# First layer: one row-maximum instruction over two neighbouring banks of scores

### Which function is being tuned?

```python
def _L0_attn_ref(x, Wq, Wk, Wv, Wo):          # H, G, HD = 32, 8, 8
    q = apply_rope((x @ Wq).reshape(b, t, H, HD).transpose(0, 2, 1, 3))
    k = apply_rope((x @ Wk).reshape(b, t, G, HD).transpose(0, 2, 1, 3))
    v = (x @ Wv).reshape(b, t, G, HD).transpose(0, 2, 1, 3)
    k, v = jnp.repeat(k, H // G, axis=1), jnp.repeat(v, H // G, axis=1)
    scores = jnp.einsum('bhqd,bhkd->bhqk', q, k)
    scores = jnp.where(causal, -jnp.inf, scores)
    attn = softmax(scores / jnp.sqrt(HD), axis=-1)
    ctx = jnp.einsum('bhqk,bhkd->bhqd', attn, v)
    return swapaxes(ctx, -2, -1).reshape(b, t, D) @ Wo

xn = _layernorm(x)
x = x + _L0_attn_ref(xn, ...) * _silu(_L0_ffn_ref(xn, ...))
xn = _layernorm(x)
return x + _L1_attn_ref(xn, ...) * _silu(_L1_ffn_ref(xn, ...))
```

### Which lines change?

Banks 0 to 3 become one PSUM tensor, `ring`, of four banks. One reduction now reads two neighbouring banks (1024 elements per partition) and writes 8 maxima (u = 0) or 4 (u = 1 with 2); there are 12 per batch in place of 24. The fills are put in the order u0 of one `hj`, u0 of the next, u1 and u2 of the first, u1 and u2 of the next, so that each pair has one shape. TensorE signals once per pair, after its second fill, and before the first fill of a pair it waits for the reduction of the pair before the last one. On VectorE the reduction stands at the tick of the pair's second fill; at that of the first there is nothing.

```diff
-        m["bank"] = [ctx.enter_context(nc.psum_tensor(f"bank{i}", [P, 512], F32)) for i in range(8)]
+        m["ring"] = ctx.enter_context(nc.psum_tensor("ring", [P, 4 * 512], F32))
+        m["bank"] = [m["ring"][:, i * 512:(i + 1) * 512] for i in range(4)]
+        m["bank"] += [ctx.enter_context(nc.psum_tensor(f"bank{i}", [P, 512], F32)) for i in range(4, 8)]
...
+    ROW_PAIRS = ROW_FILLS // 2
+    ROW_ORDER = [f for hj in range(0, HJ, 2) for f in ((hj, 0), (hj + 1, 0), (hj, 1), (hj, 2), (hj + 1, 1), (hj + 1, 2))]
...
                     for f in range(ROW_FILLS):
-                        hj, u = f // 3, f % 3
-                        if f >= 4:
-                            pe.wait_ge(s["row_max"], 1 + ROW_FILLS * b + f - 3)
+                        hj, u = ROW_ORDER[f]
+                        if f >= 4 and f % 2 == 0:
+                            pe.wait_ge(s["row_max"], 1 + ROW_PAIRS * b + f // 2 - 1)
                         o = RING[f % 4]
...
-                        ins.then_inc(s["row_scores"], 1)
-                        yield
-                    pe.wait_ge(s["row_max"], 1 + ROW_FILLS * b + ROW_FILLS)
+                        if f % 2 == 1:
+                            ins.then_inc(s["row_scores"], 1)
+                        yield
+                    pe.wait_ge(s["row_max"], 1 + ROW_PAIRS * b + ROW_PAIRS)
...
+                    heads = nmax[:].rearrange("p i (h g j) -> p i h g j", h=2, g=4)
                     for f in range(ROW_FILLS):
-                        hj, u = f // 3, f % 3
+                        if f % 2 == 0:
+                            yield
+                            continue
+                        hj, u = ROW_ORDER[f - 1]
                         h, j = hj // 4, hj % 4
-                        o = RING[f % 4]
-                        dve.wait_ge(s["row_scores"], 1 + ROW_FILLS * b + f + 1)
-                        heads = nmax[:].rearrange("p i (h g j) -> p i h g j", h=2, g=4)
+                        o = m["ring"][:, 1024 * (f // 2 % 2):1024 * (f // 2 % 2) + 1024]
+                        dve.wait_ge(s["row_scores"], 1 + ROW_PAIRS * b + f // 2 + 1)
                         if u == 0:
-                            dst, src = heads[:, 0, h, :, j], o[:].rearrange("p (g t) -> p g t", g=4)
+                            dst = heads[:, 0, h, :, j:j + 2].rearrange("p g j -> p j g")
+                            src = o.rearrange("p (j g t) -> p j g t", j=2, g=4)
                         else:
-                            dst, src = heads[:, 1, h, 2 * u - 2:2 * u, j], o[:].rearrange("p (g t) -> p g t", g=2)
+                            dst, src = heads[:, 1, h, :, j], o.rearrange("p (g t) -> p g t", g=4)
                         V.tensor_reduce(dst, src, AX.X, ALU.max, negate=True).then_inc(s["row_max"], 1)
                         yield
```

### Where does the old version spend its time?

How to read it: one execution, slowest core, us unless ns; L and a number is a source line. 1 busy time by engine, 2 the same in 40 slices (tenths; PEclk the granted TensorE clock), 3 DMA queues, 4 the chain that set the end, 5 groups by cost and what they waited for, 6 DMA issues and landing times. The chain is left out here.

```text
span 1200.4 us, 18520 instructions
## 1 busy us (share of the span) xinstructions
PE 1004.4 (84%) x5139; PEld 638.4 (53%) x5140; DVE 666.0 (55%) x1726; ACT 441.6 (37%) x953; POOL 267.3 (22%) x410
## 2 busy tenths in 40 slices
PE   2553579989989989989989988739999999899997
PEld 2431235545545545545555555317766677676675
DVE  5447028348258248248258257147677686775862
ACT  2210323533533533633633533304433443434433
POOL 2077512112112112112121120441120210202000
PEclk9986689999999999999999999959999999999999
DMA  4198001111011111111011110420110110101000
GB/s 153 36 247 196 3 23 41 37 45 44 28 44 44 37 35 47 33 44 44 27 44 44 36 44 28 144 76 10 44 45 9 53 31 23 45 9 53 10 10 10
DMA packets 37374, 59.18 MB, mean 49 GB/s; under 512 B 8835, under 2 KB 31442, under 8 KB 36834
## 3 DMA queue, kind: packets, MB, share of 16 engines
q1 hardware_dynamic: 26626, 35.75, 10.3%
q0 software_dynamic: 9664, 22.04, 6.7%
q10 hardware_dynamic: 1056, 1.05, 0.3%
HBM read 41.24 MB, written 16.98 MB: 49 GB/s over the span
## 5 line engine op out<-in xcount | busy, mean ns | idle before, releaser
L726 PE MATMUL bank<-large,expert_work 128*128 x316 | 149.0, 594 | 0.0
L792 ACT ACTIVATE shared<-bank 128x512 f32<-128x512 f32 x192 | 111.6, 598 | 93.1 <-PE bank L669 57.3
L1004 DVE TENSOR_SCALAR expert_work<-bank 128x256 f32<-128x256 f32 x79 | 33.6, 425 | 201.2 <-PE bank L726 198.2
L967 DVE TENSOR_REDUCE nmax<-bank 128x2 f32<-128x512 f32 (+1 forms) x192 | 119.6, 683 | 1.8 <-PE bank L617 1.7
L509 POOL COPY rows_no<-block_tokens 128x1 uint32 (+1 forms) x79 | 18.1, 229 | 429.4 <-PE bank L708 407.3
L828 ACT ACTIVATE expert_work<-expert_work 128x256 f32<-128x256 f32 x79 | 33.0, 417 | 192.3 <-DVE expert_work L1004 192.3
L667 PE MATMUL bank<-qT,kT 128*128 128x512 f32 x128 | 64.7, 505 | 34.6 <-DMA shift<-nmaxT 31.0
L1348 PE MATMUL bank<-xnT,large 128*128 128x256 f32 (+1 forms) x384 | 92.9, 381 | 0.0
L513 POOL DMA_INDIRECT rows_in<-normed_rows,rows_no x79 | 81.5, 1031 | 23.3 <-issue 20.4
L746 PE MATMUL bank<-w,expert_work 128*128 x316 | 83.1, 386 | 0.0
L726 PEld LDWEIGHTS bank<-large,expert_work 128*128 128x128 f32 x316 | 57.5, 190 | 42.4 <-issue 39.4
(11 more groups left out here) (244 smaller groups left out, 2112.1 us busy)
## 6 DMA issues: line engine op xcount, KB each, us to landing
expert_rows<-expert_work SPq DMA_DIRECT2D x79, 128.0 KB, 1.8
large<-in_w SPq DMA_DIRECT2D x2, 4096.0 KB, 29.0
w<-in_w SPq DMA_DIRECT2D x2, 2048.0 KB, 33.5
attention_rows<-s_sb SPq DMA_DIRECT2D x9, 256.0 KB, 2.2
large<-attention_rows SPq DMA_DIRECT2D x9, 256.0 KB
normed_rows<-t_r SPq DMA_DIRECT2D x8, 256.0 KB, 2.2
out_x<-dout SPq DMA_DIRECT2D x8, 256.0 KB, 2.2
shift<-nmaxT SPq DMA_DIRECT2D x96, 6.0 KB
```

What stands on the lines that cost most here:

```text
L726: ins = pe.matmul(HB[:], rowsT[:, c * P:(c + 1) * P], w1[:, c, bass.ds(e * 2 * I, 2 * I)], start=False, stop=(c == KC - 1))
L792: act.activation(dst, S[f % 2][:], ACT.Exp, scale=float(HD0) ** -0.5).then_inc(s["probs"], 1)
L967: V.tensor_reduce(dst, src, AX.X, ALU.max, negate=True).then_inc(s["row_max"], 1)
```

### How fast was the old version?

| | us |
|---|---|
| time before, median of 3 (1200.53 to 1201.57) | 1201.27 |
| the profiled execution's own time | 1202.21 |
| its span | 1200.4 |
| TensorE matmuls busy | 1004.4 (84%) |
| VectorE busy | 666.0 (55%) |
| ScalarE busy | 441.6 (37%) |

### What was predicted before the run?

It took VectorE and in-order TensorE as both near their limit in the middle batches. Added hand-over waits of +1.45 us less 0.6 saved gave about +0.85 us per batch, +6 us over seven batches: 1207 us, range 1199 to 1214.

### Faster or slower?

New time over old: 1.0081, so slower.

The changed kernel takes 1211.03 us (median of 6, 1207.94 to 1215.08) against 1201.42 us (median of 6, 1194.17 to 1204.33) before: the ratio is 1.0081, with a 95% interval of 1.0049 to 1.0114. It is slower by 0.8%, and the interval leaves no change out. The profiled execution after took 1215.08 us, span 1213.3.

A forecast was written before the change was run, and what follows sets the result against it.

The forecast's parts named there:

- merging saves only a fixed cost: VectorE's row maxima: a 1024-element reduction takes about 1.21 us against 1.20 for two, saving 0.07 us per pair, 0.8 per batch.
- the saving is only partly on the path: Middle batches: the 0.8 us saved counts only where TensorE waits for VectorE, so 0.6 us per batch comes back.
- TensorE gets banks back later: Row fills in middle batches: a fill waits for both banks of a pair; +0.45, +0.15 and +0.35 us per batch.
- three places: Fills delayed by paired banks: the fifth (+0.45 us), one at 295.64 (+0.35 us), and a similar place between (+0.15 us).
- The middle one: A similar place between the fifth fill and the fill at 295.64, put at some 0.15 us.
- the end is half a microsecond later: Before TensorE's transpose: the last reduction, behind three expert operations, is twice as large, +0.5 us per batch.
- nothing after the stretch takes it back: After each batch's stretch: the +0.85 us per batch was counted whole, seven batches with experts giving +6 us.
- the first batch changes nothing: First batch: VectorE sets the pace, but its maxima then wait for a DMA (31.0 us before second scores); nothing counted.
- The other side: Rival: VectorE's pace sets nearly the whole stretch, hand-over hides in its backlog, saving returns whole, 1195.4 us; faster 0.15.

### Why was the prediction right in direction and low in size?

**The main cause.** In each batch of layer 0, TensorE fills banks with scores and VectorE reduces them to maxima. The change makes VectorE and TensorE hand over banks of scores in pairs, with the same four banks. With only that hand-over added to the new order of fills, and one-bank reductions kept, the stretch from the first row fill to the transpose of the maxima grew from 21.78 to 24.20 us per batch (+2.42), and the kernel's ratio to before was 1.0110 (1.0052 to 1.0168). The merged instruction takes 0.38 us of that back, and the new order, alone, is worth another 0.11 us. Against the kernel before that leaves +1.93 us per batch (1.83 to 2.04 in the seven batches with experts), 13.4 us in all by the two traces; by the times it is 9.6 us, 0.81% with an interval of 0.49% to 1.14%, that is 5.9 to 13.7 us.

**That merging saves only a fixed cost: right.** The prediction put a reduction of 1024 elements at 1.21 us; the profile shows 1221 ns, against 683 ns for one of 512, and two in a row take 2.35 us, a pace of 1.13 as forecast. Its 0.27 us per 256 elements was taken from the row of another operation (a tensor_scalar of 256 elements, 0.42 us); that it fits the reduction (1221 - 683 = 538 ns for 512 elements) was in part luck. The Trainium skill, "VectorE: DVE Perf Modes", in the section on the TRN2 errata, gives (N+151)/0.96 ns for an fp32 tensor_tensor add of N elements. Carried over to these reductions, which are another operation, it gives 691 and 1224 ns as an estimate, and this trace's 683 and 1221 ns lie within about 1% of it. The Trainium skill, "VectorE: DVE Perf Modes", in its rules for kernel authors, advises for chained VectorE operations to minimise their count. For VectorE alone the trace agrees: its busy time in the stretch fell by 0.45 us. The stretch grew all the same, by 1.93 us, because TensorE waited for pairs.

**That the saving is only partly on the path: right in kind, too hopeful in size.** The prediction let 0.6 of 0.8 us per batch come back. With all hand-overs in pairs in both kernels, 192 one-bank reductions cover 120.9 us and 96 merged ones 115.1 us, which is 0.73 us per batch, and the stretch is 0.38 us shorter with the merged ones: about half came back and not three quarters. This term was too large by 0.2 us.

**That TensorE gets banks back later: right in kind, and the step that was mis-sized.** It was put at 0.45 + 0.15 + 0.35 = 0.95 us, from three places. With the whole hand-over in pairs and one-bank reductions the last fill starts 21.26 us after the first, against 19.44 us with the same order of fills and single hand-over: +1.82 us, about twice the forecast. Nearly all of it, 1.67 us, comes with the taking back in pairs alone; the late start of VectorE alone gives 0.11 us there. In the changed kernel 1.39 us are left (20.94 against 19.55), with the merged instruction and the order already paid back. By the start of the expert blocks' first large matmul in each third of the stretch (3.85, 11.86 and 18.23 us after the first fill before; 4.50, 12.97 and 19.61 us after), the three places cost 0.65, 0.46 and 0.27 us of this. The middle one was forecast at 0.15 without a row to work it out from. VectorE does seven reductions in a row there before the change, and TensorE's fills began 0.04 to 0.05 us after each of the first ones, so nothing was left to hide a longer reduction: after the change the fill waited 0.67 us. Behind it in TensorE's fixed order stands the expert work, and VectorE's next expert operations then waited 0.71 us for that, where none of their waits was long enough to be listed before. By how much this return path enlarges the loss was not measured by itself.

**That the end is half a microsecond later: right.** The prediction said +0.5 us for the last reduction before the transpose being twice as large, behind three expert operations. From the last fill to the transpose the traces show 2.34 us before and 2.88 after, +0.54; starting VectorE late, alone, gave +0.60 in the same place, and undoing only the last pair brought it back to 2.34.

**That nothing after the stretch takes it back: right.** The distance from batch to batch grew by 1.83 us (87.95 to 89.78), nearly the whole 1.93.

**That the first batch changes nothing: not settled.** In the first batch, which has no expert work, the stretch became 0.9 us shorter (16.62 to 15.75), and the second scores then waited 15.7 us for the DMA of the maxima (18.5 before). That wait hides what the stretch gave: in the seven traces it is 13.9 to 18.5 us long, without following the length of the stretch. The second batch began 2.95 us earlier after the change (189.10 against 192.05 us); whether that is the change's doing, one trace of each cannot say.

**The sum.** Forecast per batch: 0.95 for banks coming back later, 0.5 for the end, less 0.6 saved: +0.85, which gave +6 us and 1207 us. The same terms, measured between the kernels that differ in them: 1.82 + 0.60 - 0.38, and -0.11 for the new order, which was not in the sum: +1.93. Each of the three terms was too favourable to the change, and banks coming back later alone makes 0.87 of the 1.08 us missing per batch. By the seven stretches (+13.4 us against +6) the forecast was 7.4 us low, by the kernel's time (+9.6) 3.6 us; the range of 1199 to 1214 us held it. The other side, VectorE's pace setting nearly the whole stretch and the saving coming back whole (1195.4 us), fell: VectorE's own idle time in the stretch rose from 0.99 to 3.37 us.

**What stays open.** The total after exceeds that before by 9.6 us, the stretches by 13.4 us. The difference lies within the interval of the ratio, and the earlier start of the second batch in the trace could be part of it; it isn't explained further. Whether a ring of six banks would keep the saving without the loss wasn't tried, since the other four banks are in use here.

### What carries over to other kernels?

Merging two instructions across a hand-over halves the number of places in a ring: four banks given by one are four stages, in pairs only two. Before merging, price the fixed cost saved (here 0.07 us per pair) against the longer wait at each place where the producer has other work queued in order behind its fill (here 0.24 to 0.67 us, three times a batch) and against the last item, whose added length is exposed whole (0.54 us). If merging is wanted, keep the last one single (0.56 us per batch here, seen in the distance between batches and not in the total), and read the price off the producer's idle time in the stretch, not off the consumer's busy time.

### What did the runs show that was not expected?

The two halves of a hand-over are far from equal and almost add (0.71 + 1.67 against 2.42 us). Starting the consumer late cost 0.11 us up to the last fill and 0.60 us behind it; returning banks late cost 1.67 us, all of it before the last fill, in a stretch where each engine was already busy about 95% of the time (20.77 and 20.90 of 21.89 us).

The spread of the whole time, about 10 us and more among the executions of one kernel, probably does not come from this stretch: in each of seven traces, one per kernel, it repeats within 0.1 us over five batches. Other executions were not traced, so this is not shown. What does vary between the traces lies before it: the first row fill of the second batch, behind the first batch's wait for the DMA of the maxima, starts between 186.20 and 197.15 us. The four kernels in which banks are taken back in pairs have the four earliest starts (186.20 to 191.60 us, the other three 192.05 to 197.15 us); with one trace each it stays open whether that is chance. So a change of a few tenths of a microsecond per batch is seen in the trace's pitch and not in the time.
